# Orders of all five engines laid anew, 18 of 32 drives on VectorE instead of 10

**Profiler page.** One profiled execution on the slowest core, in us unless ns is written; L12 is line 12 of the kernel. 1 busy time (PEld: TensorE's weight loads), 2 busy tenths in 40 slices (PEclk: granted clock), 3 DMA queues, 4 the chain that ended last, 5 costly groups with the idle time before them and its releaser, 6 DMA issues.

```text
span 272.9 us, 4481 instructions; the slowest of 8 cores (264.8 to 272.9 us)
## 1 busy us (share of the span) xinstructions
PE 203.9 (75%) x1457; PEld 187.4 (69%) x1457; DVE 182.3 (67%) x493; ACT 180.3 (66%) x417; POOL 73.3 (27%) x68
## 2 busy tenths in 40 slices
...
GB/s 129 213 247 263 29 4 0 2 0 7 0 2 1 5 214 174 106 50 77 0 104 58 2 154 2 1 33 290 66 59 173 0 0 1 2 0 2 10 1 10
...
## 3 DMA queue, kind: packets, MB, share of 16 engines
...
HBM read 16.47 MB, written 0.26 MB: 61 GB/s over the span
## 4 chain that ended last, share of the span: by engine, by line
PE 36%; DVE 25%; issue 15%; ACT 12%; POOL 7%; DMA 2%; SPq 1%; DVEq 0%; POOLq 0%; ACTq 0%
PE work L1200 10%; POOL drive L467 5%; PE p_y L1265 4%; PE work L1183 4%; PE work L1117 3%; DVE drive L922 3%; ACT hid L1002 3%; ACT p_y L1073 3%; PE work L1119 3%; PE work L1118 3%; DVE drive L467 3%; DMA w1f<-in_L_ffn_W 2%; DVE drive L892 2%; DVE acc L756 2%; PE p_mix L1247 2%
## 5 line engine op out<-in xcount | busy, mean ns | idle before, releaser
L1002 ACT ACTIVATE hid<-work,cols 128x256 f32<-128x256 f32 (+1 forms) x192 | 70.5, 440 | 35.2 <-PE work L1119 23.2
L1200 PE MATMUL work<-w,hid 128*128 128x128 f32 x640 | 78.0, 276 | 0.0
L1200 PEld LDWEIGHTS work<-w,hid 128*128 128x128 f32 x640 | 74.4, 192 | 0.6 <-issue 0.3
L467 POOL TENSOR_TENSOR drive<-dtu,bc 128x1024 f32<-128x1024 f32 x17 | 42.6, 2532 | 45.7 <-issue 22.4
L1117 PE MATMUL work<-x_hi,w_hi 128*128 128x256 f32 x128 | 42.0, 328 | 8.3 <-ACT hid L1002 4.7
L1073 ACT ACTIVATE p_y<-after,a_neg 128x512 f32<-128x512 f32 (+1 forms) x64 | 34.7, 576 | 12.0 <-DVE drive L892 11.4
L756 DVE SCALAR_TENSOR_TENSOR acc<-work,cw,acc 128x128 f32<-128x128 f32 x80 | 24.6, 345 | 24.0 <-PE work L1200 23.1
L1119 PE MATMUL work<-x_hi,w_lo 128*128 128x256 f32 x128 | 37.5, 293 | 0.0
L1118 PE MATMUL work<-x_lo,w_hi 128*128 128x256 f32 x128 | 37.5, 293 | 0.0
L892 DVE SCALAR_TENSOR_TENSOR drive<-p_y,drive 128x512 f32<-128x512 f32 (+1 forms) x64 | 33.2, 550 | 4.8 <-ACT p_y L1073 4.6
L1117 PEld LDWEIGHTS work<-x_hi,w_hi 128*128 128x128 f32 x128 | 25.8, 201 | 11.8 <-ACT hid L1002 5.3
...
## 6 DMA issues: line engine op xcount, KB each, us to landing
...
```

Source lines behind the costliest of these rows:

```text
L467: return ops.tensor_tensor(dst, x, b, ALU.mult)
L1002: s.activation(hid_part(f, e, m), bank(("w1", f, e, m))[:, 0:P * PASSES[f][1]], ACT.Gelu, bias=b1_col[:, e * M + m:e * M + m + 1]).then_in ...
L1200: last = t_.matmul(bank(step)[:, j * D:j * D + D], hid_part(f, e, m)[:, j * P:j * P + P], w2[:, e, m, :], start=m == 0, stop=m == M - 1)
```

**Starting point.**

| what | value |
|---|---|
| time, median of 3 | 274.88 us (274.65 to 275.62) |
| profiled execution | 275.54 us, span of its slowest core 272.9 us |
| spans of the 8 cores | 264.8 to 272.9 us |
| TensorE busy | 203.9 us (75%) |
| VectorE busy | 182.3 us (67%) |
| ScalarE busy | 180.3 us (66%) |
| GpSimd busy | 73.3 us (27%) |
| chain that ended last | TensorE 36%, VectorE 25%, issue 15%, ScalarE 12%, GpSimd 7% |

**Computes.**

```python
x = x + 0.5 * ffn(layernorm(x))     # 8 experts, 2 chosen; h = gelu(xf @ W1[e] + b1[e]); out += cw[:, e] * (h @ W2[e] + b2[e]); layernorm
x = x + mamba(layernorm(x))
x = x + 0.5 * ffn(layernorm(x))

# mamba: 256 channels, 16 states each
xz = hidden @ in_proj_w; x, z = split(xz)
x = silu(causal_conv4(x) + conv_b)
dt_low, Bm, Cm = split(x @ x_proj_w)
dt = softplus(dt_low @ dt_proj_w + dt_bias)
h_t = exp(dt_t * A) * h_(t-1) + dt_t * B_t * u_t     # over the tokens
y_t = sum_n h_t[n] * C_t[n]
return ((y + D_param * x) * silu(z)) @ out_proj_w
```

**Change tried.** The lists of all engines are reordered. Eight drives move from GpSimd to VectorE: VectorE now makes drives 0 0, 0 1, 0 4 to 0 9, 0 13 to 0 15, 1 4, 1 7, 2 2, 2 3, 3 0, 3 2 and 3 3, and GpSimd the other 14. The lists of TensorE and ScalarE keep their steps and are shuffled within the passes: products, folds' exps and decays stand a few places earlier or later. SyncE loads the B and C pieces in another order. No function changes. The cut below holds VectorE's list from the second half of pass 2 to the scans, and GpSimd's.

```diff
 PROGRAM = {
...
     "dve": """
...
-1, low 1, dt_read 1, gate 2 1, gate 2 2, ratio 1, gate 2 3, softplus 1, suffix 0, drive 0 1, drive 0 2, drive 0 0,
-gate 2 4, gate 2 5, fold 0 0, drive 0 3, fold 0 1, drive 0 4, fold 0 2, gate 2 6, fold 0 3, gate 2 7, fold 0 4, fold
-0 5, fold 0 6, out_norm 2, gate 3 0, gate 3 1, out_apply 2, m_norm 2, fold 0 7, m_apply 2, m_split 2, fold 0 8,
-drive 0 9, fold 0 9, fold 0 10, silu 2, fold 0 11, fold 0 12, low 2, fold 0 13, fold 0 14, fold 0 15, gate 3 2, fold
-0 16, fold 0 17, gate 3 3, ratio 2, fold 0 18, gate 3 4, fold 0 19, dt_read 2, softplus 2, drive 1 0, gate 3 5, fold
-0 20, fold 0 21, gate 3 6, fold 0 22, fold 0 23, gate 3 7, fold 0 24, out_norm 3, fold 0 25, fold 0 26, out_apply 3,
-m_norm 3, fold 0 27, m_apply 3, m_split 3, fold 0 28, fold 0 29, suffix 1, fold 0 30, fold 0 31, silu 3, fold 1 0,
-fold 1 1, low 3, fold 1 2, fade, fold 1 3, dt_read 3, ratio 3, fold 1 4, fold 1 5, softplus 3, fold 1 6, z_silu,
-fold 1 7, fold 1 8, fold 1 9, fold 1 10, fold 1 11, fold 1 12, fold 1 13, fold 1 14, fold 1 15, drive 2 3, join,
-drive 3 2, scan 0 1, scan 0 2, scan 0 3, carry 2, scan 0 0, carry 3, carry 0, carry 1, seen 0 0, seen 0 1, seen 0 2,
...
+silu 1, low 1, dt_read 1, ratio 1, gate 2 1, gate 2 2, softplus 1, gate 2 3, suffix 0, drive 0 1, drive 0 0, fold 0
+0, fold 0 1, fold 0 2, gate 2 4, fold 0 3, gate 2 5, fold 0 4, gate 2 6, drive 0 8, drive 0 5, drive 0 9, drive 0 7,
+gate 2 7, out_norm 2, fold 0 5, gate 3 0, out_apply 2, m_norm 2, gate 3 1, fold 0 6, m_apply 2, m_split 2, drive 0
+4, fold 0 7, drive 0 6, fold 0 8, fold 0 9, silu 2, fold 0 10, fold 0 11, low 2, fold 0 12, gate 3 2, fold 0 13,
+fold 0 14, dt_read 2, fold 0 15, fold 0 16, gate 3 3, fold 0 17, gate 3 4, ratio 2, drive 0 13, drive 0 14, drive 0
+15, gate 3 5, softplus 2, suffix 1, fold 0 18, gate 3 6, fold 0 19, fold 0 20, gate 3 7, fold 0 21, fold 0 22,
+out_norm 3, fold 0 23, fold 0 24, out_apply 3, m_norm 3, fold 0 25, fold 0 26, m_apply 3, fade, m_split 3, fold 0
+27, drive 1 4, fold 0 28, fold 0 29, fold 0 30, silu 3, fold 0 31, fold 1 0, low 3, fold 1 1, fold 1 2, fold 1 3,
+dt_read 3, fold 1 4, ratio 3, drive 1 7, fold 1 5, softplus 3, fold 1 6, fold 1 7, fold 1 8, fold 1 9, fold 1 10,
+fold 1 11, drive 2 2, fold 1 12, fold 1 13, z_silu, fold 1 14, drive 2 3, fold 1 15, drive 3 2, join, drive 3 0,
+scan 0 3, scan 0 1, scan 0 2, scan 0 0, carry 1, carry 2, carry 0, carry 3, seen 0 0, seen 0 1, seen 0 3, seen 0 2,
...
     "pool": """
-pre_norm 0, pre_norm 1, beta 0, beta 1, out_norm 0, m_norm 0, out_norm 1, m_norm 1, drive 0 5, drive 0 8, drive 0 7,
-drive 0 6, out_norm 2, m_norm 2, drive 0 11, drive 0 13, drive 0 10, drive 0 12, drive 0 14, drive 1 1, drive 0 15,
-drive 1 3, out_norm 3, m_norm 3, drive 1 5, drive 1 7, drive 1 4, drive 1 2, drive 1 6, drive 2 0, drive 2 2, drive
-2 1, drive 3 1, drive 3 0, pre_norm 2, pre_norm 3, beta 2, beta 3, out_norm 4, out_norm 5""",
+pre_norm 0, pre_norm 1, beta 0, beta 1, out_norm 0, m_norm 0, out_norm 1, m_norm 1, drive 0 2, drive 0 3, out_norm
+2, m_norm 2, drive 0 12, drive 0 10, drive 0 11, drive 1 0, drive 1 1, out_norm 3, m_norm 3, drive 1 5, drive 1 2,
+drive 1 6, drive 1 3, drive 2 1, drive 2 0, drive 3 1, pre_norm 2, pre_norm 3, beta 2, beta 3, out_norm 4, out_norm
+5""",
...
```

More of the change, by code:

```diff
@@ L51 @@
 turn_x 0, columns, logits 0, w1 0 0 0, w1 0 0 1, w1 0 0 2, w1 0 0 3, w1 0 1 0, w1 0 1 1, w1 0 1 2, w1 0 1 3, w1 0 2
[L52 to L75, removed]
+0, w1 0 2 1, w1 0 2 2, w1 0 2 3, turn_cw 0, w1 0 3 0, w1 0 3 1, w1 0 3 2, w2 0 0, base 0, w2 0 1, w1 0 3 3, w2 0 2,
@@ new lines @@
+w1 0 4 0, w2 0 3, w1 0 4 1, w1 0 4 2, turn_x 1, w1 0 4 3, w1 0 5 0, w1 0 5 1, w1 0 5 2, w1 0 5 3, w2 0 4, w1 0 6 0,
+turn_x 2, w1 1 0 0, w2 0 5, w1 0 6 1, w1 0 6 2, turn_x 3, w1 1 0 1, w1 0 6 3, w1 1 0 2, w1 0 7 0, logits 1, w1 1 0
+3, w1 0 7 1, w1 1 1 0, w1 0 7 2, w1 0 7 3, w1 1 1 1, w2 0 6, w2 0 7, w1 1 1 2, w1 1 1 3, turn_cw 1, w1 1 2 0, w1 1 2
+1, w1 1 2 2, w1 1 2 3, w1 1 3 0, w1 1 3 1, base 1, w2 1 0, w2 1 1, w1 1 3 2, w1 1 3 3, m_turn 0, w2 1 2, in_x 0, w1
+1 4 0, w2 1 3, w1 1 4 1, w1 1 4 2, w1 1 4 3, w1 1 5 0, w1 1 5 1, x_proj 0, w1 1 5 2, w1 1 5 3, dt_proj 0, w1 1 6 0,
@@ new lines @@
+w2 1 4, w1 1 6 1, w1 1 6 2, w1 1 6 3, w1 1 7 0, w2 1 5, w1 1 7 1, w1 1 7 2, w1 1 7 3, w2 1 6, w2 1 7, turn_cw 2, w1
+2 0 0, w1 2 0 1, w1 2 0 2, w1 2 0 3, w1 2 1 0, base 2, w1 2 1 1, w1 2 1 2, w1 2 1 3, w1 2 2 0, w2 2 0, w1 2 2 1,
+m_turn 1, w1 2 2 2, w1 2 2 3, in_x 1, w1 2 3 0, turn_cw 3, w1 2 3 1, w1 2 3 2, w1 2 3 3, w1 2 4 0, w1 2 4 1, x_proj
+1, base 3, dt_proj 1, w2 2 1, w2 2 2, w1 2 4 2, w1 2 4 3, w1 2 5 0, w2 2 3, w1 2 5 1, w1 2 5 2, w1 2 5 3, w1 2 6 0,
+w1 3 0 0, w1 2 6 1, w1 3 0 1, w1 2 6 2, w1 2 6 3, w2 2 4, w2 2 5, w1 3 0 2, w2 2 6, w1 3 0 3, w1 3 1 0, w1 2 7 0, w1
@@ new lines @@
+3 1 1, w1 2 7 1, w1 3 1 2, w1 2 7 2, w1 3 1 3, w1 2 7 3, w1 3 2 0, w1 3 2 1, w2 2 7, w2 3 0, w1 3 2 2, w1 3 2 3, w2
+3 1, w1 3 3 0, w1 3 3 1, w1 3 3 2, w1 3 3 3, w1 3 4 0, m_turn 2, w1 3 4 1, w1 3 4 2, w1 3 4 3, w1 3 5 0, in_x 2, w2
+3 2, w1 3 5 1, x_proj 2, w1 3 5 2, dt_proj 2, w2 3 3, w2 3 4, w1 3 5 3, w1 3 6 0, w1 3 6 1, w2 3 5, w1 3 6 2, w1 3 6
+3, w1 3 7 0, w1 3 7 1, w1 3 7 2, w1 3 7 3, w2 3 6, w2 3 7, m_turn 3, in_x 3, x_proj 3, dt_proj 3, in_z, ysum 0 0,
+ysum 0 1, ysum 0 2, ysum 0 3, out_proj 0, ysum 1 0, turn_x 4, w1 4 0 0, w1 4 0 1, w1 4 0 2, w1 4 0 3, ysum 1 1, w1 4
@@ new lines @@
+1 0, w1 4 1 1, w1 4 1 2, w1 4 1 3, w1 4 2 0, logits 2, w1 4 2 1, w1 4 2 2, w1 4 2 3, w1 4 3 0, ysum 1 2, w1 4 3 1,
+w1 4 3 2, w1 4 3 3, w1 4 4 0, w1 4 4 1, w1 4 4 2, w2 4 0, ysum 1 3, w2 4 1, turn_cw 4, w1 4 4 3, out_proj 1, base 4,
+w2 4 2, w2 4 3, w1 4 5 0, w2 4 4, w1 4 5 1, turn_x 5, w1 4 5 2, w1 4 5 3, w1 4 6 0, logits 3, w1 4 6 1, w1 5 0 0, w1
+4 6 2, w1 4 6 3, w1 5 0 1, w1 4 7 0, w1 4 7 1, w1 5 0 2, w1 4 7 2, w1 4 7 3, w2 4 5, w1 5 0 3, w2 4 6, w2 4 7,
+turn_cw 5, w1 5 1 0, w1 5 1 1, w1 5 1 2, w1 5 1 3, base 5, w1 5 2 0, w2 5 0, w1 5 2 1, w2 5 1, w1 5 2 2, w1 5 2 3,
@@ L76 @@
+w1 5 3 0, w1 5 3 1, w1 5 3 2, w1 5 3 3, w2 5 2, w1 5 4 0, w1 5 4 1, w2 5 3, w1 5 4 2, w1 5 4 3, w1 5 5 0, w1 5 5 1,
+w1 5 5 2, w1 5 5 3, w1 5 6 0, w2 5 4, w2 5 5, w1 5 6 1, w1 5 6 2, w1 5 6 3, w1 5 7 0, w1 5 7 1, w1 5 7 2, w1 5 7 3,
+w2 5 6, w2 5 7""",
     "act": """
 turn_x 0, split 0, split 1, split 2, split 3, route_top 0, w1 0 0 0, w1 0 0 1, w1 0 0 2, w1 0 0 3, w1 0 1 0, w1 0 1
-1, w1 0 1 2, w1 0 1 3, w1 0 2 0, w1 0 2 1, turn_cw 0, w1 0 2 2, split 4, w1 0 2 3, w1 0 3 0, base 0, w1 0 3 1, split
@@ L79 @@
[L79 to L103, removed]
+1, w1 0 1 2, w1 0 1 3, w1 0 2 0, w1 0 2 1, w1 0 2 2, w1 0 2 3, split 4, w1 0 3 0, w1 0 3 1, turn_cw 0, split 5,
@@ new lines @@
+split 6, base 0, split 7, w1 0 3 2, w1 0 3 3, w1 0 4 0, w1 0 4 1, w1 0 4 2, w1 0 4 3, w1 0 5 0, w1 0 5 1, w1 0 5 2,
+turn_x 1, w1 0 5 3, w1 0 6 0, turn_x 2, w1 1 0 0, w1 0 6 1, w1 0 6 2, turn_x 3, w1 0 6 3, w1 0 7 0, w1 1 0 1, w1 1 0
+2, w1 1 0 3, w1 0 7 1, w1 1 1 0, w1 0 7 2, w1 0 7 3, route_top 1, w1 1 1 1, w1 1 1 2, w1 1 1 3, w1 1 2 0, w1 1 2 1,
+w1 1 2 2, turn_cw 1, base 1, w1 1 2 3, w1 1 3 0, w1 1 3 1, w1 1 3 2, w1 1 3 3, m_turn 0, silu 0, w1 1 4 0, w1 1 4 1,
+w1 1 4 2, w1 1 4 3, w1 1 5 0, w1 1 5 1, w1 1 5 2, w1 1 5 3, dt_read 0, w1 1 6 0, sp_tanh 0, w1 1 6 1, w1 1 6 2, w1 1
@@ new lines @@
+6 3, w1 1 7 0, sp_exp 0, w1 1 7 1, w1 1 7 2, w1 1 7 3, turn_cw 2, w1 2 0 0, w1 2 0 1, w1 2 0 2, w1 2 0 3, w1 2 1 0,
+w1 2 1 1, w1 2 1 2, squares 0, base 2, w1 2 1 3, w1 2 2 0, m_turn 1, w1 2 2 1, w1 2 2 2, w1 2 2 3, silu 1, w1 2 3 0,
+w1 2 3 1, w1 2 3 2, w1 2 3 3, w1 2 4 0, turn_cw 3, w1 2 4 1, a_setup, dt_read 1, sp_tanh 1, sp_exp 1, squares 1, w1
+2 4 2, w1 2 4 3, w1 2 5 0, w1 2 5 1, w1 2 5 2, w1 2 5 3, w1 2 6 0, w1 3 0 0, w1 2 6 1, w1 3 0 1, w1 2 6 2, w1 2 6 3,
+fold 0 0, fold 0 1, fold 0 2, fold 0 3, fold 0 4, w1 3 0 2, w1 3 0 3, w1 3 1 0, w1 2 7 0, w1 3 1 1, w1 2 7 1, w1 3 1
@@ new lines @@
+2, w1 2 7 2, w1 3 1 3, w1 2 7 3, w1 3 2 0, w1 3 2 1, fold 0 5, fold 0 6, base 3, fold 0 7, w1 3 2 2, w1 3 2 3, w1 3
+3 0, w1 3 3 1, w1 3 3 2, w1 3 3 3, w1 3 4 0, m_turn 2, w1 3 4 1, w1 3 4 2, w1 3 4 3, w1 3 5 0, fold 0 8, fold 0 9,
+silu 2, fold 0 10, fold 0 11, fold 0 12, fold 0 13, fold 0 14, dt_read 2, fold 0 15, fold 0 16, sp_tanh 2, fold 0
+17, sp_exp 2, w1 3 5 1, w1 3 5 2, w1 3 5 3, w1 3 6 0, w1 3 6 1, squares 2, w1 3 6 2, w1 3 6 3, w1 3 7 0, w1 3 7 1,
+w1 3 7 2, w1 3 7 3, fold 0 18, fold 0 19, fold 0 20, fold 0 21, fold 0 22, fold 0 23, fold 0 24, fold 0 25, fold 0
@@ new lines @@
+26, fold 0 27, m_turn 3, fold 0 28, fold 0 29, fold 0 30, silu 3, fold 0 31, fold 1 0, fold 1 1, fold 1 2, fold 1 3,
+dt_read 3, fold 1 4, sp_tanh 3, sp_exp 3, fold 1 5, fade, squares 3, fold 1 6, fold 1 7, fold 1 8, fold 1 9, fold 1
+10, fold 1 11, fold 1 12, z_silu, fold 1 13, fold 1 14, fold 1 15, decay 0 3, decay 0 1, decay 0 2, scale_u, decay 0
+0, decay 1 0, decay 1 1, decay 1 3, decay 1 2, turn_x 4, w1 4 0 0, w1 4 0 1, w1 4 0 2, w1 4 0 3, w1 4 1 0, w1 4 1 1,
```

(16 more changed lines are left out.)

10 lines of the change are left out of this document (7 added, 3 removed).

**Outcome.** Faster: a run takes 2.4% less time than it did.

The changed kernel takes 268.99 us (median of 4 runs, 268.33 to 269.15) against 275.25 us of the kernel before on the same chip: a ratio of 0.9758, 95% interval 0.9726 to 0.9791, or 6.3 us less. The spans of its eight cores are 257.1 to 267.0 us, where they were 264.8 to 272.9. The eight drives that moved to VectorE are a net number: the lists show eleven that went from GpSimd to VectorE and three (0 2, 0 3 and 1 0) that went the other way.

The account below looks back on a forecast made before the run. VectorE was taken to bind from 105 to 237 us; 274.9 us plus 9.7 of added drives, less 5.9 of collisions and 6.0 hidden, gave 272.7 us, 8 times in 10 between 268.3 and 277.3 us.

Parts of the forecast that it names:

- VectorE is the engine that binds from 105 to 237 us: Between 105 and 237 us VectorE is busiest: 112.0 of 132 us, against TensorE 75.6 and ScalarE 93.4.
- three collisions would go: Both late xm normalisations run free of GpSimd drives, about 1.9 us saved each, and the join's small product, 2.1 us.
- tanh_x, a step of the last unit ahead of its softplus, would still collide: The last unit's tanh_x step probably still collides after the change; no size was given.
- the moved drives would cost 9.7 us and hide 6 of them: Eight drives add 9.7 us to VectorE; about 6 hide near its waits up to 200 us, mostly for ScalarE.
- the sum: Kernel time before, plus added drive work, less freed collisions and hidden drive time: 274.9 + 9.7 - 5.9 - 6.0 = 272.7 us.
- The collision term: Saving of 5.9 us together, at the two late xm normalisations and the small product into faded.
- The rival: New drives hide only 2 us, one collision stays: about 278.6 us; slower by over 0.5% was given 0.23.

**Why the prediction was right on the cause and wrong on the size.**

The main cause of the 6.3 us is that GpSimd's long drives no longer stand in the way of short VectorE instructions on the path: a GpSimd drive of 2.4 us that starts just ahead of a VectorE instruction working from SBUF holds it to its end. In the kernel before this struck, on six of the eight cores, the normalisations into xm of the last two units (2.59 and 2.56 us for a pair that takes 0.60) and on all eight the small product of the join (2.33 us, free 0.18). With two drives given back to GpSimd so that both normalisations are held again, and VectorE's work 2.4 us lighter, the changed kernel took 275.4 us, all that it had gained. With three collisions lifted and one drive moved, the kernel before took 271.85 us instead of 275.33. The drives on VectorE are chiefly the means by which the orders keep clear.

*Held time* is how much longer than unhindered VectorE's instructions took on one core, over xm, tanh_x, softplus, suffix, drives and join; its median over the cores is 10.8 us before and 2.5 after.

- That VectorE is the engine that binds from 105 to 237 us held in so far as time lifted from it came through to the end. But three of the new drives lie in a wait for TensorE: with four given back to GpSimd, these three among them, VectorE idled 4.78 us at that place and the kernel took the same 269.0 us.
- That three collisions would go, at both late normalisations and at the join, for 5.9 us together: right. By the medians of the eight cores they gave 2.0, 2.0 and 2.1 us. That tanh_x, a step of the last unit ahead of its softplus, would still collide was right for four of the eight cores, the slowest among them.
- That the moved drives would cost 9.7 us and hide 6 of them, 3.7 us net: near. VectorE's idle time from the first suffix to the first scan fell by 5.9 us, from 16.8 to 10.9. By the trace medians 7.1 us were gained; 1.6 of that in the head and 8.3 us by held time, which leaves a cost of 2.8 us for the drives and all else. The count of eight drives was net: eleven went to VectorE and three came back.
- What failed is the sum, 274.9 + 9.7 - 5.9 - 6.0 = 272.7 us: a fall of 2.2 us was forecast and 6.3 us were measured, because one term was too small and one was missing. The collision term was put at 5.9 us for three places, and held time fell by 8.3 us. One of VectorE's first three drives had taken 3.40 us instead of 1.21 and sp_r, a step of the softplus, 1.5 instead of 0.69, both under a GpSimd drive, and neither had a term; the tanh_x step, 2.3 us instead of 0.43, was taken as staying held and came free, or nearly so, on four cores. The 8.3 us are net of a suffix scan that is newly held on five cores (2.77 us instead of 0.68). The longest time in the drive's row, 3,395 ns beside a median of 1,214, had pointed to the first of them. The missing term is the orders of the first two passes, before 105 us. With these passes alone put back to the old order the changed kernel took 270.44 us, 1.5 us more; 1.2 us of that are there at the first suffix, and whether the rest is theirs or comes of collisions that this run meets more of (5.1 us of held time in the median against 2.5) was not separated.
- With the measured terms the same sum gives 274.9 + 9.7 - 8.3 - 5.9 - 1.5 = 268.9 us. That it falls so near the 268.99 is partly luck, since held and idle time are medians of the cores and the metric is the slowest. The stated range, 268.3 to 277.3 us, held the result, close to its lower end. The rival, drives that hide hardly at all, did not come about.

The parts don't add up exactly. Putting two collisions back cost 6.4 us, more than the 3.9 us that they lasted; in the shifted schedule the suffix scan and tanh_x were held on every core, held time rose by 5.7 us in all, and VectorE waited 1.0 us for drives on GpSimd. In the changed kernel itself the core that was held least (0.4 us in all) had a span of 257.1 us and the one held most (5.2 us) 267.0; from the first suffix to the end, that is 159.3 against 167.1 us, 7.8 us for 4.8 us of held time. Why a held microsecond goes with more than one there was not isolated. Nor were the drives moved alone, with the old orders, so how much of the remaining 1.3 us (6.3 less 3.5 and 1.5) is theirs stays open.
